# Depthwise convolutions on TensorE: single taps as 64x64 products in place of tap pairs as 128x64 products

## What was changed

Each product now covers one tap and a 64x64 quarter of the array: row half r holds the lines of two channel groups, and the two products of a row half go to the two column halves. Products of two neighbouring banks run together: bank 2i keeps its halves, bank 2i+1 swaps them, so that the four products of one tap lie on the four quarters. There are 3, 5 and 7 taps, 32 products per tap over all channels, 480 in all. The lines are stored once, padded, without a shifted copy; Gelu of a level overwrites them, and VectorE reads its gate products from there. In the odd banks the halves are swapped after the first level; VectorE crosses them back at the second, and the weights `Wh` are reordered. The bands of all levels have places of their own and are loaded together. The last level is finished in six steps, the last four of them half banks. On TensorE the gates' products come before the second slot's queries.

```diff
-PASSES = tuple((kk + 1) // 2 for kk in KERNELS)
-BAND = tuple(P * n for n in PASSES)
+BAND = tuple(C * kk for kk in KERNELS)
+LINED_AT = CQ * sum(BAND)
+STEPS = ((0, 0, 4), (1, 0, 4), (2, 0, 2), (3, 0, 2), (2, 2, 4), (3, 2, 4))
...
-        BANDS = sb("BANDS", [P, LINED_AT + 2 * LINED])
+        BANDS = sb("BANDS", [P, LINED_AT + LINED])
...
+        LINEV = BANDS[:, LINED_AT:LINED_AT + LINED].rearrange("p (s m w) -> p s m w", s=NS, w=WP)
+        def inner(channels):
+            return LINEV[:, :, BH * channels.start:BH * channels.stop, PAD:PAD + W]
+        def channels_of(q, lo=0, hi=4):
+            return slice(4 * q + lo, 4 * q + hi)
...
             load_bands(0, range(CQ), "band0_loaded")
             load_bands(1, range(CQ), "band1_loaded")
-            for n, done in enumerate((("conv_mm0", 4), ("conv_mm1", 2))):
-                sp.wait_ge(sem(done[0]), done[1])
-                load_bands(2, BANDS2[n], f"band2_loaded{n}")
+            load_bands(2, range(CQ), "band2_loaded")
...
             contexts(1)
+            act.wait_ge(sem("gate_mm"), 1)
+            nc.scalar.activation(GROW, unit(2), ACT.Identity, bias=BC[:, GB:GB + 1]).then_inc(sem("grow_ready"), 1)
             queries(1)
-            act.wait_ge(sem("bands_zeroed"), 2)
-            act.wait_ge(sem("lin_ready"), NS)
-            for q in range(4):
-                for z in range(2):
-                    ins = nc.scalar.activation(bank_of(padded(z, 1), q), bank_of(pair_lines(LIN, z), q), ACT.Copy)
...
             def gelu(l, q):
-                if l + 1 < LEVELS:
-                    for z in range(2):
-                        for on in range(2):
-                            ins = nc.scalar.activation(bank_of(padded(z, on), q), bank[PAIR * z:PAIR * (z + 1), :].rearrange(
-                                "p (s m w) -> p s m w", s=NS, w=W), ACT.Gelu)
-                    ins.then_inc(sem("padded"), 1)
-                nc.scalar.activation(lines(CT[l])[:, :, 4 * q:4 * (q + 1)].rearrange("p s c g w -> p s (c g w)"),
-                                     bank.rearrange("p (s n) -> p s n", s=NS), ACT.Gelu
-                                     ).then_inc(sem(f"conv_out{l}"), 1)
+                act.wait_ge(sem(f"conv_mm{l}"), q // 2 + 1)
+                if l == 1:
+                    act.wait_ge(sem("gated0"), q + 1)
+                nc.scalar.activation(inner(channels_of(q)), ps[:, 4 * l + q, :].rearrange("p (s m w) -> p s m w", s=NS, w=W),
+                                     ACT.Gelu).then_inc(sem(f"conv_out{l}"), 1)
+            def last_gelu(n):
+                q, lo, hi = STEPS[n]
+                act.wait_ge(sem("conv_mm2"), n // 2 + 1)
...
+            def gated_across(channels, to):
+                for s in range(NS):
...
+                    for r in range(2):
+                        here, there = slice(PAIR * r, PAIR * (r + 1)), slice(PAIR * (1 - r), PAIR * (2 - r))
+                        ins = TT(lined(to, channels)[there, s], v[here], f[here], ALU.mult)
...
             for q in range(4):
-                for z in range(2):
-                    ins = cp(bank_of(padded(z, 0), q), bank_of(pair_lines(LIN, z), q))
...
+            for q in range(4):
+                dve.wait_ge(sem("conv_out0"), q + 1)
+                gated(0, channels_of(q), Z).then_inc(sem("gated0"), 1)
+            dve.wait_ge(sem("gated0"), 4)
             for q in range(4):
-                ins = gated(0, q, Z)
+                dve.wait_ge(sem("conv_out1"), q + 1)
+                link(gated_across(channels_of(q), Z1) if q % 2 else gated(1, channels_of(q), Z1))
+                ins = add(channels_of(q))
             link(ins)
-            for q in range(4):
-                ins = add_gated(1, q)
+            for n in range(len(STEPS) - 2):
+                dve.wait_ge(sem("conv_out2"), n + 1)
+                sum_lines(channels_of(*STEPS[n]))
+                link(gated(2, channels_of(*STEPS[n]), Z1))
+                ins = add(channels_of(*STEPS[n]))
             link(ins)
-            for q in range(3):
-                sum_lines(q)
-                ins = add_gated(2, q)
...
             turn_half(0)
             turn_half(1)
+            link(add(one, slice(1, NS)))
             modulate(0)
...
             def layer3(s):
                 contexts(s)
+                gates(s)
                 if s == 1:
                     queries(s)
-                gates(s)
...
-            def conv(l, q):
...
-                    for t in range(passes):
-                        at = PAD - r + 2 * t
-                        for z in range(2):
...
-                            last = mm(o[PAIR * z:PAIR * (z + 1)], band[:, z, :, t], v, t == 0, t == passes - 1)
-                last.then_inc(sem(f"conv_mm{l}"), 1)
+            def conv(l, i, lo, hi, banks):
+                kk = KERNELS[l]
+                for c in range(lo, hi):
+                    for t in range(kk):
+                        at = PAD - kk // 2 + t
+                        for r in range(2):
+                            rows = slice(PAIR * r, PAIR * (r + 1))
+                            for odd in range(2):
+                                ch = 4 * (2 * i + odd) + c
+                                band = bands_of(l, range(ch, ch + 1))[rows, C * t:C * (t + 1)]
+                                v = LINEV[rows, :, BH * ch:BH * (ch + 1), at:at + W]
+                                to = 1 - r if odd else r
+                                o = ps[PAIR * to:PAIR * (to + 1), banks + odd, :].rearrange(
+                                    "p (s c g w) -> p s c g w", s=NS, c=4, g=BH)[:, :, c]
+                                last = mm(o, band, v, t == 0, t == kk - 1)
                 last.then_inc(sem(f"conv_mm{l}"), 1)
...
+            for i in range(2):
+                conv(0, i, 0, 4, 2 * i)
...
+            for i in range(2):
+                pe.wait_ge(sem("conv_out0"), 2 * (i + 1))
+                conv(1, i, 0, 4, 4 + 2 * i)
+            pe.wait_ge(sem("band2_loaded"), 16)
+            pe.wait_ge(sem("conv_out1"), 2)
+            conv(2, 0, 0, 4, 0)
+            pe.wait_ge(sem("conv_out1"), 4)
+            conv(2, 1, 0, 2, 2)
+            conv(2, 1, 2, 4, 4)
             pe.wait_ge(sem("conv_out1"), 4)
             pe.wait_ge(sem("conv_out2"), 2)
-            stay_busy(1, 9)
+            stay_busy(1, 4)
```

More of the change, by code:

```diff
@@ L50 @@
 LINED = NS * CQ * BH * WP
-BAND = tuple(P * n for n in PASSES)
[L55 to L60, removed]
+BAND = tuple(C * kk for kk in KERNELS)
+BAND_AT = tuple(CQ * sum(BAND[:l]) for l in range(LEVELS))
+LINED_AT = CQ * sum(BAND)
+STEPS = ((0, 0, 4), (1, 0, 4), (2, 0, 2), (3, 0, 2), (2, 2, 4), (3, 2, 4))
 XRING = 4
@@ L220, in build @@
         GROW, GATES = place(3, 0), place(3, 1)
-        LIN = CT1 = places(0)
-        CT = [places(5), CT1, places(6)]
+        CT2 = places(6)
         Z, Z1 = places(7), R[:, :]
@@ L238, in bands_of, with lined, spread_gates @@
         def bands_of(l, channels):
-            at = BAND_AT[l][channels.start]
+            at = BAND_AT[l] + channels.start * BAND[l]
             return BANDS[:, at:at + len(channels) * BAND[l]]
[L242 to L254, removed]
+        LINEV = BANDS[:, LINED_AT:LINED_AT + LINED].rearrange("p (s m w) -> p s m w", s=NS, w=WP)
[3 more added lines that the diff above has]
+            return slice(4 * q + lo, 4 * q + hi)
         def lines(v):
             return v.rearrange("p (s c g w) -> p s c g w", s=NS, c=CQ, g=BH)
-        def lined(v, q):
-            return lines(v)[:, :, 4 * q:4 * (q + 1)]
+        def lined(v, channels):
+            return lines(v)[:, :, channels]
         def gates_of(l, s):
-            v = GATES.rearrange("p (w u s g l) -> p u s l g w", w=W, s=NS, g=BH, l=4)[:, 0, s, l, :, :]
-            return v.rearrange("p (o g) w -> p o g w", o=1).to_broadcast([P, 4, BH, W])
+            v = GATES.rearrange("p (u s g l w) -> p u s l g w", w=W, s=NS, g=BH, l=4)[:, 0, s, l, :, :]
+            return v.rearrange("p (o g) w -> p o g w", o=1)
+        def spread_gates(l, s, channels):
+            return gates_of(l, s).to_broadcast([P, channels.stop - channels.start, BH, W])
         ident, pairm, rowm, meanm = KC[:, IDENT, :], KC[:, PAIRM, :], KC[:, ROWM, :], KC[:, MEANM, :]
@@ L322, in half_squares @@
                 nc.gpsimd.tensor_tensor(SQ[:, ch % 2, CHUNK // 2:CHUNK], v, v, ALU.mult).then_inc(sem("pool_squared"), 1)
-            def zero_bands(n):
-                at = LINED_AT + LINED * n
-                nc.gpsimd.memset(BANDS[:, at:at + LINED], 0.0).then_inc(sem("bands_zeroed"), 1)
             for ch in range(ACT_WHOLE, NCH):
                 half_squares(ch)
-            zero_bands(0)
-            zero_bands(1)
+            nc.gpsimd.memset(BANDS[:, LINED_AT:LINED_AT + LINED], 0.0).then_inc(sem("bands_zeroed"), 1)
             pool.wait_ge(sem("mhalf_set"), 1)
@@ L350, in _ @@
                 nc.gpsimd.tensor_scalar(XBS[:, s, :], XBS[:, s, :], PB2[:, 0:1], None, ALU.add).then_inc(sem("xb_ready"), 1)
```

(145 more changed lines are left out.)

## The program it belongs to

```python
y = einsum('bhwc,cd->bhwd', x, Wf) + bf          # x is _gn(x) here
q, ctx, gates = y[..., :C], y[..., C:2*C], y[..., 2*C:]
ctx_all = zeros_like(ctx)
for l, k in enumerate((k0, k1, k2)):             # depthwise 3x3, 5x5, 7x7, SAME
    ctx = gelu(dwconv_same(ctx, k))
    ctx_all = ctx_all + ctx * gates[..., l:l+1]
ctx_global = gelu(mean(ctx, axis=(1, 2), keepdims=True))
ctx_all = ctx_all + ctx_global * gates[..., 3:]
x_out = q * (einsum('bhwc,cd->bhwd', ctx_all, Wh) + bh)
# layer norm over channels, gamma, beta, then a projection Wp
```

## Where the time went without the edit

| what | value |
|---|---|
| time, median of 3 runs | 240.69 us (240.53 to 241.39) |
| profiled execution, its own time | 240.29 us |
| its span on the slowest core (core 7) | 238.7 us |
| TensorE busy with products | 207.8 us (87%) |
| TensorE weight loads | 130.3 us (55%) |
| VectorE busy | 158.5 us (66%) |
| ScalarE busy | 134.8 us (56%) |
| GpSimd busy | 27.9 us (12%) |

### Profiler output for the unedited kernel

How to read it: one execution, slowest core, us unless ns; L and a number is a source line. 1 busy time by engine, 2 the same in 40 slices (tenths; PEclk the granted TensorE clock), 3 DMA queues, 4 the chain that set the end, 5 groups by cost and what they waited for, 6 DMA issues and landing times.

```text
span 238.7 us, 6554 instructions; the slowest of 8 cores (234.5 to 238.7 us)
## 1 busy us (share of the span) xinstructions
PE 207.8 (87%) x2626; PEld 130.3 (55%) x2626; DVE 158.5 (66%) x266; ACT 134.8 (56%) x190; POOL 27.9 (12%) x25
## 2 busy tenths in 40 slices
PE   6998798998958887999999979889979989999991
PEld 6764454545535664236542435453369979994430
DVE  2258959998997456573177988956792356896443
ACT  2156559986776675685446430012699999313362
POOL 0000303345000000000000020000810000002032
PEclk9999999999988998899999899999999999999998
DMA  4997414497000000000009950000000991000013
GB/s 73 350 315 251 147 58 159 154 281 253 3 4 0 3 1 0 0 3 5 3 25 335 314 211 0 3 0 0 0 3 10 316 337 50 3 0 0 0 44 132
DMA packets 3772, 22.96 MB, mean 96 GB/s; under 512 B 544, under 2 KB 800, under 8 KB 2080
## 3 DMA queue, kind: packets, MB, share of 16 engines
q1 hardware_dynamic: 3744, 22.56, 29.1%
HBM read 21.51 MB, written 1.05 MB: 94 GB/s over the span
## 4 chain that ended last, share of the span: by engine, by line
PE 49%; DVE 16%; ACT 12%; issue 10%; DMA 8%; POOL 1%; DVEq 1%; ACTq 0%; SPq 0%; POOLq 0%
PE ps L1016 49%; DMA BANDS<-band 5%; DMA WORK<-xall 3%; ACT WORK L375 2%; ACT WORK L478 2%; ACT R L401 2%; DVE WORK L633 1%; DVE st L763 1%; POOL gm L341 1%; ACT R L473 1%; DVE WORK L789 1%; DVE PAIRS L615 1%; DVE CSUM L665 1%; DVE R L940 1%; DVE WORK L923 1%
## 5 line engine op out<-in xcount | busy, mean ns | idle before, releaser
L1016 PE MATMUL ps<-WORK,WT 64*64 64x512 f32 (+1 forms) x256 | 44.3, 623 | 3.6 <-ACT WORK L478 2.0
L478 ACT ACTIVATE WORK<-ps,BC 128x1024 f32<-128x1024 f32 x24 | 26.1, 1113 | 22.7 <-PE ps L1016 22.6
L1016 PE MATMUL ps<-BANDS 128*64 128x128 f32 x576 | 34.6, 279 | 2.7 <-DVE BANDS L929 1.5
L1016 PEld LDWEIGHTS ps<-BANDS 128*64 128x64 f32 x576 | 33.7, 178 | 4.3 <-issue 4.3
L1016 PEld LDWEIGHTS ps<-WORK,WT 64*64 64x64 f32 (+1 forms) x256 | 13.4, 143 | 24.8 <-issue 24.5
L1016 PE MATMUL ps<-WT,KC 128*128 128x256 f32 x88 | 22.7, 406 | 0.0
L633 DVE TENSOR_TENSOR WORK<-WORK,R 128x2048 f32<-128x2048 f32 x8 | 18.3, 2286 | 1.9 <-ACT R L391 1.9
L552 ACT ACTIVATE BANDS<-ps 64x512 f32<-64x512 f32 x32 | 19.2, 600 | 0.3
L1016 PE MATMUL ps<-WORK,P 64*64 64x256 f32 x256 | 17.3, 404 | 2.3 <-ACT R L401 1.2
L1016 PEld LDWEIGHTS ps<-WT,KC 128*128 128x128 f32 x88 | 16.8, 200 | 3.6 <-issue 1.4
L665 DVE TENSOR_REDUCE CSUM<-WORK 128x32 f32<-128x2048 f32 x8 | 18.2, 2276 | 0.0
(11 more groups left out here) (151 smaller groups left out, 303.8 us busy)
## 6 DMA issues: line engine op xcount, KB each, us to landing
WORK<-xall SPq DMA_DIRECT2D x7, 1024.0 KB, 6.9
BANDS<-band SPq DMA_DIRECT2D x1, 3072.0 KB, 19.3
BANDS<-band SPq DMA_DIRECT2D x1, 2560.0 KB, 12.8
BANDS<-band SPq DMA_DIRECT2D x1, 2048.0 KB, 9.8
BANDS<-band SPq DMA_DIRECT2D x1, 1536.0 KB, 11.4
WT<-wmats SPq DMA_DIRECT2D x1, 1344.0 KB, 13.3
WORK<-xall SPq DMA_DIRECT2D x2, 512.0 KB, 7.1
XOWN<-xown SPq DMA_DIRECT2D x1, 1024.0 KB, 10.7
```

What stands on the lines that cost most here:

```text
L478: nc.scalar.activation(dst, unit(unit_of(job, s)), ACT.Silu, bias=BC[:, bias:bias + 1]).then_inc(out_of(job, s)[0], 1)
L1016: return nc.tensor.matmul(o, lhsT, rhs, start=start, stop=stop)
```

## A guess before measuring

TensorE's convolutions and ScalarE's Gelus were taken to bind from 175 to 207 us, then VectorE to lag. Image sums near 209 instead of 215.5 save 6.5 us, the end unchanged: 234.0 us, range 230.0 to 239.0.

## Measured

The edit saved 4.4% of the run time.

The kernel after the change takes 229.81 us (median of 4 runs, 229.13 to 232.08) against 240.69 us before: a ratio of 0.956 (95% interval 0.949 to 0.963), 10.9 us less. The profiled execution took 229.86 us, its span on the slowest core is 227.9 us (238.7 before).

A forecast was written before the change was run, and what follows sets the result against it.

The forecast's parts named there:

- the two mechanisms: From 175 to 207 us: single-tap products overlap four at a time on TensorE, and ScalarE sheds 19.2 us of padded Gelus.
- Main cause: TensorE's convolutions: 960 single-tap records on array quarters, four overlapping, take 29.8 us instead of 576 records in 34.6 us.
- where TensorE ended before: End of the convolutions: TensorE was taken to end at 207.3 us before the change and near 204 after.
- VectorE trailed TensorE: Between convolutions and image sums: VectorE trails TensorE by about 5 us, not 8, getting its levels earlier.
- The pace: TensorE's convolution records: 31 ns each with four overlapping, against 60 ns before, making 29.8 us.
- The start: First convolution product: about 0.9 us earlier as the padding copies fall away, with the queries on TensorE now holding it.
- The end behind the image sums: The stretch from the image sums to the kernel's end was to stay unchanged.
- ScalarE off the path: ScalarE during the convolutions: 19.2 us of padded Gelus fall away, so it no longer binds.
- The bands off the path: Last level's band loads: they no longer wait for room and leave the path; no separate size given.
- VectorE's gate products "keep" 624 ns: VectorE's gate products: still 624 ns each, plus four more for the crossed banks.
- The way to slower: TensorE's weight loads do not overlap among quarters: 960 x 41 ns is 39 us, about 243 us total; chance of slower 0.12.
- issue "does not bind": TensorE's instruction issue: no limit on the convolution records, since small products go down to 20 ns each.

## Review

### Why the prediction was right in direction and too small

The prediction was 234.0 us with a range of 230.0 to 239.0; measured were 229.81 us, 0.2 us below the range. Faster was right, and so were the two mechanisms; the size was 6.7 us where 10.9 came.

- **Main cause, foreseen.** The convolution products run four side by side on the quarters of the array in place of two on its column halves. A record fell from 60 to 29 ns, and although there are 960 of them in place of 576, the stretch of the convolutions fell from 35.8 to 27.9 us. It is their lying side by side and not the smaller product by itself: with the same 960 products only reordered, so that one row half is worked off long before the other, they took 48.5 us and the kernel 249.94 us.
- **The step that failed: where TensorE ended before.** The prediction took a Gelu at 207.34 us for the last one and let TensorE end there. It was that of the third of four banks: the chain of waits leaves TensorE there, since VectorE then has a backlog, but TensorE itself went on to 211.0. The prediction's own figures spoke against 207.3: 34.6 us of products from 175.24 on end at 209.8 at the earliest. So the end of the convolutions came forward by 9.2 us (211.0 to 201.8), where the prediction had 3.3 (207.3 to 204). Of the 5.9 us that it missed, the misread end before makes about 2.5, the pace 1.9, the wait for the bands 1.1 and the earlier start 0.5.
- **What hid part of that error.** By the same reading VectorE trailed TensorE by 8 us before and was to trail by 5 after, a gain of 3 us. It trailed by 4.4 and then 3.2 us: 1.3 gained. The two errors of opposite sign left 6.5 us for the image sums, where 10.5 were measured (215.45 to 204.96); that the forecast came as near as it did owes something to this. On the chain of waits itself VectorE does not trail by less: the Gelu at which the chain leaves TensorE moved from 207.3 to 195.5, 11.8 us, and from there to the image sums VectorE takes 9.5 us in place of 8.1.
- **The pace.** 31 ns per record were assumed, 29 measured: 27.9 us in place of 29.8.
- **The start.** 0.9 us were expected from the padding copies that fall away; 1.4 were measured, with the queries on TensorE now in front, as foreseen. The end behind the image sums was to stay unchanged, and did within 0.3 us.
- **ScalarE off the path, foreseen but not priced.** ScalarE needed 2.95 us per bank before, TensorE 2.7 to 2.9 in the second level: nearly equal limits. The kernel before with half of the padded Gelus and most of the late band loads left out took 237.38 us, 3.1 less; the kernel after with ScalarE's old load put back took 237.66 us, 2.9 less. The whole change is worth 10.9 us. Such gains do not add up to the whole: each alone runs into the other limit. In the second run some 2.7 us of the loss, by estimate, is the clock, which fell behind a wait of 3.1 us: the second level took 12.0 us in place of 9.3.
- **The bands off the path.** Right; before, TensorE waited 1.1 us for them. The wait is short, but 12.78 us of the chain of waits before run through that load (`182.52 12.78 DMA BANDS<-band`). So the bands were a third limit close to the other two; no run relieved them alone.
- **VectorE's gate products "keep" 624 ns: wrong.** They take 419 ns, since the gates are now stored so that a product reads neighbouring numbers, in a part of the change that the diff above leaves out. With the old layout put back they take 612 ns again and VectorE's work behind the last level's first Gelu is 1.4 us longer; the kernel takes 231.38 us, but with intervals that overlap.
- **The way to slower, weight loads that do not overlap among quarters, is refuted.** It priced a record at 41 ns; 29 were measured, and with half the columns per product and the same 960 weight loads, bursts run at 16.4 ns per record. The Trainium skill, "TensorE: Matmul & The Clock Gate", section "LDWEIGHTS (loading the stationary operand)", gives a load time that goes by columns; for 64 columns its formula makes 53 ns, an estimate by which two row halves, each loading one after the other, could not go below about 27 ns per record. The 16.4 ns disagree with that estimate, and the measurement decides.
- **That issue "does not bind": only just.** The prediction read this from small products at 20 ns each. On the slowest core of the kernel after, TensorE paused briefly between blocks of 128 records, and the convolutions took 27.9 us; the same products without a pause took 26.8 us when the old gate layout was put back. With half the columns per product these pauses grew to 1.2 to 1.6 us, and each ended 1.4 to 1.5 us after a packet of instructions had landed.

So of the 29 ns per record on the slowest core 27.9 are TensorE's own pace and the rest pauses. The pace goes by the columns and not by the weight loads (16.4 ns in bursts with half the columns and the same loads). With half the columns instructions arrived for one record every 26 to 29 ns, pauses included, so faster products gained little there: 228.66 us.

### What to carry to other kernels

Where two engines are nearly equal limits, price a change by relieving both: here each relief alone was worth about 3 us (one of them nearer 6, by estimate, without a drop of the clock) and both 11. When small products are packed onto the array, the order in which they are issued decides: neighbours must lie on different quarters, and a different loop order of the same products cost 20 us. And before a row of the chain of waits is taken for the end of an engine's work, look at that engine's own timeline, since the chain leaves an engine as soon as a later one has a backlog.

### What the runs showed of the hardware

- **Instructions as a limit.** With half the columns per product TensorE stood idle for 8.4 us in all, with no engine or semaphore to wait for, in pieces behind each 128 records, that is, 256 instructions with the weight loads. The Trainium skill, "Runtime: NRT & Kernel Launch", section "Instruction fetch mechanics", tells that instructions are fetched in blocks of 16 KiB, which hold 256, and that crossing a block is mostly hidden. This trace agrees on the block: packets of 16 KB on the instruction queue, one for each 128 records. Hidden it is not here: each of the six idle pieces ended 1.4 to 1.5 us after such a packet had landed. The full kernel showed 0.2 us of idle time of this kind on its slowest core, but with the slower records around the pauses its convolutions took 27.9 us against 26.8 without pauses.
- **The order of small products sets their pace.** With the four quarters in turn the 960 records took 27 to 30 ns each in all levels. With the two row halves in turn, stretches of 12, 20 and 28 records gave 28, 37 to 38 and 42 ns per record, and stretches of 48 to 112 records 50.5 ns.
- **The clock after a wait.** With the old Gelu load put back, the granted clock had been 1.00 and was 0.73 and then 0.59 in the two windows of 5 us from 180 us on, behind an idle time of 3.1 us; from 183 to 189 us it was 0.50, the lower of its two levels (1.2 GHz). With the old layout of the gates, a wait of 2.2 us was followed by a window of 0.66, and the same 16 records on the chain took 5.08 us in place of 3.88.
- **A strided operand on VectorE.** A product of 256 columns takes 612 ns when one of its operands steps by 32 numbers and 419 ns when it does not; of 128 columns, 371 and 283 ns. The Trainium skill, "SBUF — State Buffer", section "Door 1: The DMA port swizzle (why `[64,N]` ≈ `[32,N]`)", tells that consecutive accesses run at full bandwidth within a line of 16 bytes and pay for each crossing; this trace agrees in direction.
